# One order of work in each slot on all engines, and one bias product per dense unit: a graph kernel on one Trainium2 core

## The chip, the cores and the metric

The kernel runs on one core of a Trainium2 chip. The metric is the device time of one execution in microseconds; the median of three runs of the kernel before is 1408.05 us (1407.2 to 1410.7). Less is better.

## What is computed

200,000 edges run between 12,500 nodes of 128 features. `dst` is sorted; its density is that of a squared uniform draw, so low nodes have many edges, high nodes few. Two layers follow, each with a residual and a layer norm:

```python
# layer 0
h    = x @ w0
agg  = segment_sum(weight[:, None] * h[src], dst, 12500)
x    = layernorm(x + relu(agg + b0))
# layer 1
agg  = segment_sum(edge_attr_128, dst, 12500)
hid  = relu(concat([x, agg], 1) @ W1.T + b1)      # 256 wide
x    = layernorm(x + hid @ W2.T + b2)
```

## The kernel before

**Groups and slots.** The edges are cut into 391 groups of 512. The first 124 groups are the head (many edges on few nodes), the other 267 are worked on one by one, one in each slot: `NS` = 267 slots, then nine more (`SLOTS_ALL` = 276) that only finish the dense part. Five engines run the same sequence of slots, each its own program in its own order; semaphores tie them together.

**What a slot does with its own group.** GpSimd fetches the 512 source rows of `x` with four indirect DMAs of 128 rows (`gather`, L801) into a ring of five slots (`ROWS_RING`); the gather of slot i waits until the sum products of slot i - 5 are done (`near_ready`). SP loads the edge features into a ring of four and those of a head group into a ring of two, each after `near_ready` of the slot whose buffer it takes. VectorE makes one-hot matrices (`make_onehot`, L872 and L875) and places (`make_place`, L882), ScalarE multiplies the one-hots by the edge weights (`weigh`, L1362). TensorE forms the sums of 32 nodes for each quarter (`near`, L1601, L1607 for a head group's features, L1613 for the gathered rows: the last one raises `near_ready`). ScalarE copies them out of PSUM (`copy_near`, L1371). In the next slot TensorE moves them to their places in a window of nodes (`place`, L1581, L1583, L1591), and VectorE adds the window to the running sums (`add_group`, L1128, and L1135, L1149).

**Head tiles.** Layer 0's head edges don't gather rows. For each of 496 tiles of 128 head edges VectorE builds lanes and keys (`make_keys`, L1103 and L1107, up to three tiles ahead), TensorE multiplies them (`tile`, L1626: one or two pieces of three bf16 matmuls each), ScalarE copies the result into a matrix A (`copy_tile`, L1387), VectorE adds the column that two tiles share (`add_tile`, L1118). Products of A with `x` held in SBUF (`contract`, L1641) give the head's sums; between tiles TensorE does a share of them.

**Dense units.** Three blocks of 128 nodes form a unit, 33 units in all (the last has two blocks). Once its sums are complete a unit goes through stages in successive slots: `z` (L1652 bias product, L1653 main product), residual and moments (VectorE, L1190, L1168, L1172), deviation (ScalarE, L1393), normalising (L1182), transposes (L1668), `hidden` (L1661, L1678), relu (L1406), `y` (L1686 bias product, L1688 main products), residual, norm and store. A bias product is a bf16 matmul that adds the bias, split in three bf16 parts, to every row.

**What sets the order.** A planner in Python (`beside`) decides before the launch which tiles and products each slot holds (`tiles_in`, `products_in`), from slot 11 to slot 243, by costs written by hand. Within a slot the order is written out by hand on each engine. On TensorE it is: placing of the slot before, sum products, then for each tile a share of the dense head products followed by the tile, then the stages of dense units. On ScalarE: weights, copy of the sums, small work, dense work, copies of the tiles. On VectorE: one-hots, places, norms, additions of the group before, small work, residuals, then keys and additions of the tiles.

## Time and profile before

| | us |
|---|---|
| median of three timed runs | 1408.05 |
| lowest and highest | 1407.2, 1410.7 |
| the profiled execution | 1412.1 |
| its span, first to last instruction | 1410.3 |
| mean granted clock of TensorE | 0.943 of full speed |

The profile is one execution. Its page has a line of busy time for each engine; a group of instructions is one source line on one engine, with its busy time, the mean of one, and what ended the idle time ahead of it. "issue" is idle time that nothing in the profile ended. Matmuls overlap, so that their durations add up to more than the time they take. The granted clock is 1.00 at 2.4 GHz and 0.50 at 1.2 GHz. Idle time before an instruction names the engine whose semaphore came last, even where it cost nothing.

### The profile page before, as it was taken

How to read it: one execution, taken by the hardware profiler on the slowest of the kernel's cores; microseconds unless marked ns; L12 is line 12 of the kernel's file. 1: busy time of each engine (PE TensorE's matmuls, PEld its weight loads, DVE VectorE, ACT ScalarE, POOL GpSimd, SP SyncE). 2: the span in 40 equal slices, each digit the busy share in tenths (PEclk: the TensorE clock that was granted, in tenths of full speed). 3: DMA queues.
4: the chain of work that ended last, by engine and by line, in shares of the span. 5: the costliest groups of instructions: out<-in, count | busy, mean ns of one | idle time of the engine just before them, and what ended most of it. 6: DMA issues, size and time to landing. Idle time of an engine off the chain costs nothing.

```text
span 1410.3 us, 42353 instructions
## 1 busy us (share of the span) xinstructions
PE 1261.6 (89%) x14442; PEld 892.9 (63%) x14442; DVE 1001.7 (71%) x3458; ACT 777.6 (55%) x2349; POOL 1053.3 (75%) x1073
## 2 busy tenths in 40 slices
PE   3578899998898999999999999999999999999775
PEld 2355567665666766666676676675676677768554
DVE  5797678887765886568868676867767866774344
ACT  7836455656463565545646565655655655654332
POOL 7777777777777777777777777777777777777771
PEclk9556999999999999999999999999999999999988
DMA  6476756555555555555533334343343433334431
GB/s 202 121 200 184 209 170 173 159 159 150 159 155 151 153 161 161 148 161 157 152 110 107 106 112 115 112 110 109 106 113 107 111 109 110 106 110 117 116 110 31
DMA packets 217719, 190.87 MB, mean 135 GB/s; under 512 B 25347, under 2 KB 183025, under 8 KB 217505
## 3 DMA queue, kind: packets, MB, share of 16 engines
q1 hardware_dynamic: 181908, 116.05, 27.8%
q0 software_dynamic: 34144, 70.00, 19.0%
q8 instruction: 120, 1.97, 0.6%
q10 hardware_dynamic: 1452, 2.10, 0.5%
q14 instruction: 95, 0.77, 0.2%
HBM read 181.64 MB, written 6.40 MB: 133 GB/s over the span
## 4 chain that ended last, share of the span: by engine, by line
PE 42%; POOL 27%; issue 11%; DMA 7%; DVE 6%; ACT 5%; SPq 3%; ACTq 1%; DVEq 0%
POOL rows L801 27%; PE chunk_ps L1641 11%; PE tile_ps L1626 11%; DMA rows<-in_x_dram,src_s 4%; PE near_ps L1601 3%; DMA head_attr<-in_attr_dram 2%; PE near_ps L1613 2%; PE dense_ps L1661 2%; PE group_ps L1591 2%; PE dense_ps L1688 2%; PE dense_ps L1678 2%; PE group_ps L1581 2%; SPq L697 1%; PE dense_ps L1653 1%; ACT weighted L1362 1%
## 5 line engine op out<-in xcount | busy, mean ns | idle before, releaser
L801 POOL DMA_INDIRECT rows<-in_x_dram,src_s x1067 | 1052.2, 986 | 326.2 <-issue 316.8
L1387 ACT ACTIVATE big<-tile_ps 128x294 f32 (+3 forms) x716 | 312.4, 465 | 211.4 <-PE tile_ps L1626 178.7
L1626 PE MATMUL tile_ps<-keys,lanes 128*128 128x392 bf16 (+3 forms) x2148 | 403.8, 321 | 26.2 <-DVE keys L1107 14.2
L1362 ACT ACTIVATE weighted<-onehot,weight_s 128x32 f32<-128x32 f32 x1068 | 255.1, 310 | 178.6 <-DVE onehot L875 172.2
L1641 PE MATMUL chunk_ps<-big 128*64 128x128 f32 x4508 | 332.7, 284 | 0.0
L1103 DVE SCALAR_TENSOR_TENSOR lanes<-ramp,lane_t,parts_t 128x384 bf16<-128x384 f16 x496 | 301.6, 608 | 7.2 <-PE tile_ps L1626 6.7
L1641 PEld LDWEIGHTS chunk_ps<-big 128*64 128x64 f32 x4508 | 241.9, 138 | 91.9 <-issue 91.9
L1626 PEld LDWEIGHTS tile_ps<-keys,lanes 128*128 128x128 bf16 x2148 | 179.2, 100 | 184.4 <-issue 79.8
L1118 DVE TENSOR_TENSOR big<-big,tile_ps 128x98 f32 x473 | 156.0, 330 | 142.3 <-ACT big L1387 132.0
L1371 ACT ACTIVATE staged<-near_ps 128x256 f32<-128x256 f32 (+1 forms) x267 | 113.1, 424 | 193.2 <-PE near_ps L1613 187.0
L1128 DVE TENSOR_TENSOR area<-area,group_ps 128x128 f32 (+11 forms) x267 | 86.5, 324 | 180.2 <-PE group_ps L1591 178.7
L1107 DVE TENSOR_SCALAR keys<-ramp,key_t 128x196 bf16<-128x196 f16 (+7 forms) x496 | 187.1, 377 | 0.0
L1613 PE MATMUL near_ps<-rows,weighted 128*32 128x128 f32 x2136 | 115.2, 289 | 49.5 <-DMA rows<-in_x_dram,src_s 44.8
L1581 PEld LDWEIGHTS group_ps<-places,staged 128*128 128x128 f32 x534 | 93.3, 202 | 56.1 <-ACT staged L1371 30.9
L1581 PE MATMUL group_ps<-places,staged 128*128 128x68 f32 (+11 forms) x534 | 102.5, 276 | 24.0 <-ACT staged L1371 23.8
L1601 PE MATMUL near_ps<-attr_sb,onehot 128*32 128x128 f32 x2136 | 119.0, 297 | 4.7 <-DMA attr_sb<-in_attr_dram 4.7
L1591 PE MATMUL group_ps<-places,staged 128*128 128x68 f32 (+11 forms) x534 | 113.3, 296 | 0.0
L1613 PEld LDWEIGHTS near_ps<-rows,weighted 128*32 128x32 f32 x2136 | 64.0, 115 | 63.6 <-issue 45.1
L875 DVE TENSOR_TENSOR onehot<-iota,local_s 128x128 f32<-128x128 f32 x267 | 75.7, 284 | 17.0 <-PE near_ps L1613 9.2
L1591 PEld LDWEIGHTS group_ps<-places,staged 128*128 128x128 f32 x534 | 86.6, 204 | 0.0
L882 DVE TENSOR_SCALAR places<-iota,place_s 128x64 f32<-128x64 f32 (+11 forms) x267 | 76.3, 286 | 0.0
L1607 PE MATMUL near_ps<-head_attr,attr_onehot 128*32 128x128 f32 x992 | 53.5, 290 | 9.9 <-DMA head_attr<-in_attr_dram 9.8
(206 smaller groups left out, 1072.2 us busy)
## 6 DMA issues: line engine op xcount, KB each, us to landing
attr_sb<-in_attr_dram SPq DMA_DIRECT2D x1032, 64.0 KB
head_attr<-in_attr_dram SPq DMA_DIRECT2D x124, 256.0 KB
rows<-in_x_dram,src_s POOLq DMA_INDIRECT x1067
big<-in_x_dram SPq DMA_DIRECT2D x13, 448.0 KB
out_dram<-hT SPq DMA_DIRECT2D x30, 192.0 KB
attr_sb<-in_attr_dram SPq DMA_DIRECT2D x8, 256.0 KB
plane_i<-in_dst_dram ACTq DMA_DIRECT2D x1, 780.0 KB, 6.5
plane_i<-in_src_dram SPq DMA_DIRECT2D x1, 780.0 KB, 6.6
```

Of the source, the lines that this page charges most:

```text
L801: pool.indirect_dma_start(rows[:, i % ROWS_RING, c, :], None, x, bass.IndirectOffsetOnAxis(ap=src_s[:, i, c:c + 1], axis=0)).then_inc(gath ...
L1103: V.scalar_tensor_tensor(lanes[:, k % TILE_RING, :, :], ramp[:, 0:P].unsqueeze(1).to_broadcast([P, PARTS, P]), lane_t[:, g, s:s + 1], part ...
L1107: V.tensor_scalar(keys[:, k % TILE_RING, 0:n], ramp[:, 0:n], key_t[:, g, s:s + 1], None, ALU.is_equal).then_inc(keys_ready, 1)
L1118: V.tensor_tensor(to, to, tile_ps[first_piece[k] % TILE_BANKS][:, 0:BLOCKS], ALU.add).then_inc(tile_added, 1)
L1362: ins = S.activation(weighted[:, i % 2, s, :], onehot[:, i % 2, s, :], ACT.Copy, scale=weight_s[:, i, s:s + 1])
L1387: S.activation(A[:, half_of[c], :, bass.ds(at + (node + skip), n - skip)], product[:, :, skip:n], ACT.Copy).then_inc(tile_copied, 1)
L1581: T.matmul(group_ps[:, P:P + w], staged[:, b, 0, :], places[:, b, 0:w], start=True, stop=True)
L1591: T.matmul(group_ps[:, 0:w], staged[:, b, 1, :], places[:, b, 0:w], start=True, stop=True).then_inc(group_ready, 1)
L1601: T.matmul(near_ps[NEAR * s:NEAR * (s + 1), 0:D], onehot[:, b, s, :], attr_sb[:, i % ATTR_RING, s, :], start=True, stop=True)
L1613: ins = T.matmul(near_ps[NEAR * s:NEAR * (s + 1), D:2 * D], weighted[:, b, s, :], rows[:, i % ROWS_RING, s, :], start=True, stop=True)
L1626: ins = T.matmul(tile_ps[v % TILE_BANKS][:, 0:n * BLOCKS], lanes[:, k % TILE_RING, r, :], keys[:, k % TILE_RING, node * BLOCKS:(node + n) ...
L1641: ins = T.matmul(chunk_ps[CHUNK * k:CHUNK * (k + 1), 0:D], A[:, half_of[c], 2 * pair + k, 0:CHUNK], x_res[:, 2 * pair + k, :], start=(pair ...
```

## The change

It does three things. On TensorE the first tile of a slot runs between the placing and the sum products; the other tiles follow the sum products as before, each now ahead of its share of the head products and not behind it. On ScalarE the copy of that first tile comes ahead of the copy of the sums, and on VectorE its keys and its addition come ahead of the small work and the dense residuals. In `z` and `y` one bias product covers the whole unit: its moving operand repeats the 128 bias columns once for each block, with a step of zero, so that a bias matmul has 384 columns (256 in the last unit) and there is one instead of three (two).

```diff
--- before.py
+++ after.py
@@ -1207,9 +1207,18 @@
                 wait(dve, u.store, u.stored)
                 normalise(1, u, u.x2, x2_ready)
 
-            made = 0
+            made = [0]
             bases = attr_bases = None
             shift_for = shifts_of(dve)
+
+            def add_tiles(first, end):
+
+                for k in range(first, end):
+                    while made[0] < min(TILES, k + TILE_RING):
+                        make_keys(made[0])
+                        made[0] += 1
+                    add_tile(k, shift_for(tile_seq[k]))
+
             dve.wait_ge(area_zeroed, 1)
             for i in range(SLOTS_ALL):
                 if i + 1 < NS:
@@ -1236,6 +1245,8 @@
                         make_chunk_place(chunk_in[i + 1])
                     if i in chunk_in:
                         add_chunk(chunk_in[i])
+                if i < NS:
+                    add_tiles(tiles_in[i][0], min(tiles_in[i][0] + 1, tiles_in[i][1]))
                 if i == 0:
                     turn_dst()
                 if 1 <= i <= 2:
@@ -1279,11 +1290,7 @@
                         dve.wait_ge(x_loaded, 16 * X_LOADS)
                     residual_0(unit(unit_at[i - 1]))
                 if i < NS:
-                    for k in range(*tiles_in[i]):
-                        while made < TILES and made < k + TILE_RING:
-                            make_keys(made)
-                            made += 1
-                        add_tile(k, shift_for(tile_seq[k]))
+                    add_tiles(tiles_in[i][0] + 1, tiles_in[i][1])
 
             wide = of_wide(dve)
             with dve.If(wide > 0):
@@ -1472,12 +1479,23 @@
                 S.activation(chunk_staged[:, :], chunk_ps[:, 0:D], ACT.Copy).then_inc(chunk_copied, 1)
 
             shift_for = shifts_of(act)
+
+            def copy_tiles(first, end):
+
+                for k in range(first, end):
+                    if k == 0:
+                        act.wait_ge(shifts_ready, 1)
+                    if k in first_of_half:
+                        act.wait_ge(A_zeroed, first_of_half[k])
+                    copy_tile(k, shift_for(tile_seq[k]))
+
             for i in range(SLOTS_ALL):
                 if i + 1 < NS:
                     if i + 1 == EARLY:
                         act.wait_ge(weight_ready, SLOTS)
                     weigh(i + 1)
                 if i < NS:
+                    copy_tiles(tiles_in[i][0], min(tiles_in[i][0] + 1, tiles_in[i][1]))
                     copy_near(i)
                 if i == 0:
                     act.wait_ge(dst_loaded, 16 * (2 + FILLS))
@@ -1512,12 +1530,7 @@
                 if i - 4 in unit_at:
                     relu(unit(unit_at[i - 4]), 0)
                 if i < NS:
-                    for k in range(*tiles_in[i]):
-                        if k == 0:
-                            act.wait_ge(shifts_ready, 1)
-                        if k in first_of_half:
-                            act.wait_ge(A_zeroed, first_of_half[k])
-                        copy_tile(k, shift_for(tile_seq[k]))
+                    copy_tiles(tiles_in[i][0] + 1, tiles_in[i][1])
                 if i - 1 in unit_at:
                     deviate(0, unit(unit_at[i - 1]))
                 if i - 6 in unit_at:
@@ -1643,14 +1656,18 @@
                 if lo < hi == PAIRS:
                     ins.then_inc(chunk_ready, 1)
 
+            def bias_of_blocks(layer, n):
+
+                return bias_parts[:, layer, :].unsqueeze(1).to_broadcast([P, n, D])
+
             def z(u):
 
                 wait(pe, sums_added, u.need)
                 wait(pe, s_ready[1], u.through)
+                T.matmul(u.ps[0][:, 0:u.nb * P], unit_rows[:, :], bias_of_blocks(0, u.nb), start=True, stop=False)
                 for c in range(u.nb):
                     to = u.ps[0][:, c * P:(c + 1) * P]
-                    T.matmul(to, unit_rows[:, :], bias_parts[:, 0, :], start=True, stop=False)
-                    ins = T.matmul(to, u.sums0[:, c * P:(c + 1) * P], w0_sb[:, :], start=False, stop=True)
+                    ins = T.matmul(to, u.sums0[:, c * P:(c + 1) * P], w0_sb[:, :], start=False, stop=(c == u.nb - 1))
                 ins.then_inc(z_ready, 1)
                 for k in range(HALVES):
                     if apart(u, k):
@@ -1681,17 +1698,20 @@
             def y(u):
 
                 pe.wait_ge(hT_ready, HALVES * u.before + HALVES)
+                T.matmul(u.ps[4][:, 0:u.nb * P], unit_rows[:, :], bias_of_blocks(1, u.nb), start=True, stop=False)
                 for c in range(u.nb):
                     to = u.ps[4][:, c * P:(c + 1) * P]
-                    T.matmul(to, unit_rows[:, :], bias_parts[:, 1, :], start=True, stop=False)
                     for k in range(HALVES):
                         ins = T.matmul(to, u.hT[:, k, c * P:(c + 1) * P], w2_sb[:, k, :], start=False,
-                                       stop=(k == HALVES - 1))
+                                       stop=(c == u.nb - 1 and k == HALVES - 1))
                 ins.then_inc(y_ready, 1)
 
             for i in range(SLOTS_ALL):
                 if 0 < i <= NS:
                     place(i - 1)
+                first, end = tiles_in[i] if i < NS else (0, 0)
+                if first < end:
+                    tile(first)
                 if i < NS:
                     near(i)
                 if i == 1:
@@ -1705,12 +1725,12 @@
                     pe.wait_ge(bias_ready, 1)
                 if i < NS:
 
-                    (c, lo, hi), (first, end) = products_in[i], tiles_in[i]
+                    c, lo, hi = products_in[i]
                     shares = max(1, end - first)
                     for k in range(shares):
+                        if k > 0:
+                            tile(first + k)
                         contract(c, lo + (hi - lo) * k // shares, lo + (hi - lo) * (k + 1) // shares)
-                        if first + k < end:
-                            tile(first + k)
                 if i in unit_at:
                     z(unit(unit_at[i]))
                 if i - 2 in unit_at:
```

## Rows read from the trace of the kernel before

**Rows 1.** the page's part 1: busy us, share of the span, instructions.
```profile
PE 1261.6 (89%) x14442; PEld 892.9 (63%) x14442; DVE 1001.7 (71%) x3458; ACT 777.6 (55%) x2349; POOL 1053.3 (75%) x1073
```

**Rows 2.** gathers: by line, one line's view, waits (us, times, longest).
```profile
L801 POOL DMA_INDIRECT rows<-in_x_dram,src_s x1067 | 1052.2, 986 | 326.2 <-issue 316.8 <-PE near_ps L1613 8.2 <-DMA src_s<-in_src_dram 1.2
...
L801 POOL DMA_INDIRECT rows<-in_x_dram,src_s x1067: 941/947/1632, 3.0 to 1379.2; - x178
...
POOL rows L801 <- issue: 316.8, 1039, 0.3
POOL rows L801 <- PE near_ps L1613: 8.2, 27, 0.3
```

**Rows 3.** timeline (start us, us, engine, line): slots 32 and 37; tiles.
```profile
185.47 0.40 PE L1613 MATMUL near_ps<-rows,weighted 128*32 128x128 f32 x8
...
195.25 0.94 POOL L801 DMA_INDIRECT rows<-in_x_dram,src_s  x1 [0.30 <-issue]
...
500.80 3.91 PE L1626 MATMUL tile_ps<-keys,lanes 128*128 128x392 bf16 x12
...
506.06 2.17 PE L1626 MATMUL tile_ps<-keys,lanes 128*128 128x392 bf16 x12
```

**Rows 4.** stretch by engine: busy (x starts), clock, DMA; one wait.
```profile
200.00:1300.00 1100.00, 1045.50 (x12369) 743.59 (x12370) 806.50 (x2771) 622.41 (x1893) 840.43 (x852) 0.99 0.47 131
...
PE near_ps L1613 <- DMA rows<-in_x_dram,src_s: 44.8, 40, 3.7
```

**Rows 5.** waits, one line's view, by line: tile additions, copied sums.
```profile
DVE big L1118 <- ACT big L1387: 132.0, 151, 4.5
...
L1118 DVE TENSOR_TENSOR big<-big,tile_ps x473: 266/332/394, 78.1 to 1277.0; 128x98 f32 x158
...
L1371 ACT ACTIVATE staged<-near_ps 128x256 f32<-128x256 f32 (+1 forms) x267 | 113.1, 424 | 193.2 <-PE near_ps L1613 187.0 <-issue 5.3
```

**Rows 6.** timeline: gathers (L801) and VectorE's keys and one addition.
```profile
257.86 1.33 POOL L801 DMA_INDIRECT rows<-in_x_dram,src_s  x1 [0.30 <-PE near_ps L1613]
259.49 1.29 POOL L801 DMA_INDIRECT rows<-in_x_dram,src_s  x1 [0.30 <-issue]
...
258.28 0.42 DVE L1107 TENSOR_SCALAR keys<-ramp,key_t 128x784 bf16<-128x784 f16 x1
259.11 0.34 DVE L1118 TENSOR_TENSOR big<-big,tile_ps 128x98 f32 x1 [0.41 <-ACT big L1387]
...
259.88 0.42 DVE L1107 TENSOR_SCALAR keys<-ramp,key_t 128x784 bf16<-128x784 f16 x1
...
512.35 0.94 POOL L801 DMA_INDIRECT rows<-in_x_dram,src_s  x1 [0.30 <-issue]
...
512.00 0.42 DVE L1107 TENSOR_SCALAR keys<-ramp,key_t 128x784 bf16<-128x784 f16 x1
...
513.10 0.42 DVE L1107 TENSOR_SCALAR keys<-ramp,key_t 128x784 bf16<-128x784 f16 x1
```

**Rows 7.** GpSimd alone in four stretches: busy (x starts), clock, DMA.
```profile
200.00:300.00 100.00, 76.79 (x77) 1.00 0.57 161
700.00:800.00 100.00, 76.00 (x79) 0.98 0.39 109
200.00:1290.00 1090.00, 832.86 (x844) 0.99 0.47 132
1290.00:1379.00 89.00, 67.39 (x71) 0.88 0.40 112
```

**Rows 8.** timeline of the tail: layer 0's products, the last gather.
```profile
1380.92 0.22 PE L1652 MATMUL dense_ps<-bias_parts,unit_rows 128*128 128x128 bf16 x1 [1.34 <-DVE s L1197]
1380.97 0.44 PE L1653 MATMUL dense_ps<-w_sb,area 128*128 128x128 f32 x2
1381.25 0.22 PE L1652 MATMUL dense_ps<-bias_parts,unit_rows 128*128 128x128 bf16 x1
...
1379.25 0.94 POOL L801 DMA_INDIRECT rows<-in_x_dram,src_s  x1 [0.30 <-issue]
```

## The prediction

> **What bounds the kernel now.** I read four views in this order. The first part of the page makes TensorE look like the bound: 1261.6 of the span's 1410.3 us, 89%, while GpSimd shows 1053.3 us, 75% [rows 1]. The second view is that of one line, GpSimd's row gathers, with the list of waits. It turns the picture round. 1067 gathers run from 3.0 to 1379.2 us. Before 1039 of them GpSimd idles for 0.3 us that no engine causes. Before 27 of them a product of TensorE is named, but again with 0.3 us at most [rows 2]. So no gather ever waited: a gather takes 0.99 us, the fixed gap 0.30 us, and 1067 x 1.29 = 1377 us is the whole stretch from 3.0 to the end of the last gather at 1380.2. The rest, 30.1 us, is a tail. "Idle <-PE" there is the last releaser's name, not a loss.
>
> Third, how near is a gather to waiting? Gathers of slot i+5 wait for the sum products of slot i. The tightest place I found is slot 32: its products end at 185.47 + 0.40 = 185.87 us, and the first gather of slot 37 starts at 195.25 us, 9.4 us later [rows 3]. TensorE may fall 9.4 us further behind before GpSimd stops even once. Fourth, TensorE between 200 and 1300 us: 1045.5 of 1100 us busy at a granted clock of 0.99, so 54.5 us spare in 212 slots [rows 4]; over the run it waits 44.8 us for gathered rows [rows 4], which is the sign of an engine that has caught up with GpSimd.
>
> The time is thus made of three terms: the length of a gather (942 ns at best, 947 median, 1632 at worst [rows 2]), 1067 gaps of 0.30 us, and the tail.
>
> **The change, part by part.** (1) One tile moves ahead of the sum products on TensorE. No instruction is added or removed. The products of the slot end later by one tile. A tile of two pieces is 6 of the 12 matmuls that take 2.17 us at the full clock, so 1.1 us, and 6 of 12 in 3.91 us at half clock, so 2.0 us [rows 3]. Who sees it: GpSimd's gathers five slots on (9.4 us of room become 7.4), and SP's loads four slots on for the edge rows and two slots on for the head rows (a slot is 5.16 us, so 10.3 us of room for the latter; a load that comes late delays TensorE, which has the same 7.4 us). On the path to the end: 0. If the cover is gone, each microsecond of it is a microsecond of time.
>
> (2) ScalarE copies the first tile before it copies the sums. Queued behind that copy is the copy of the sums (424 ns on average [rows 5]), and behind that the placing products of the next slot. When the copy runs, TensorE still does the sum products; and after them comes a share of the dense products or the next tile. By the planner's arithmetic 197 slots hold tiles: 114 three, 71 two, 12 one, and only 5 of those with one (all before slot 18) have no product behind it. So the copy stays covered; uncovered it would cost about 0.5 us a slot of TensorE's time (bounds 0 and 5 x 0.5 = 2.5 us, inside the room). 0 on the path.
>
> (3) VectorE makes the keys of a later tile and adds the first tile before it does residual and moments of a dense unit. Behind its new wait (for ScalarE's copy) stand those two, then ScalarE's deviation and, two slots later, the transposes. The dense stages lie whole slots apart, and TensorE has room. 0 on the path.
>
> (4) But VectorE touches GpSimd, and this is where the sum can move. A gather that starts at 257.86 us, with a keys instruction beginning 0.42 us into it, lasts 1.33 instead of 0.95 us. The next starts at 259.49, keys begin 0.39 us in, and it lasts 1.29. Where the keys begin 0.75 us into the gather of 512.35, that gather lasts 0.94 [rows 6]. So it costs 0.34 to 0.38 us when keys begin near 0.4 us of a gather, and nothing when they begin late in it. The stage without tiles confirms it from the other side: 67.39 us for 71 gathers, 0.949 each, against 832.86 for 844, 0.987 each, from 200 to 1290 us [rows 7]. The excess over 0.947 is (1052.2 - 1067 x 0.947) = 42 us of the run's time [rows 2, 7].
> What does the new order do to it? With no wait, keys follow keys by 1.1 us (512.00 to 513.10) and step through the harmless part; after a wait of 0.41 us before an addition the next keys came 1.60 us later (258.28 to 259.88) and hit [rows 6]. VectorE waits 151 times, 132.0 us, for a copied tile before an addition [rows 5]. If half of these are first tiles, now copied sooner by the 0.7 us or more of the sum products, up to 75 waits go; if half of the keys behind them had hit, that is 75 x 0.5 x 0.35 = 13 us less. But the wait can return before the second tile, which now comes after sum products and dense share: up to 114 slots x 0.5 x 0.35 = 20 us more. Neither end has more for it than the other. What the trace gives as a scatter of the same work: 76.79 us for 77 gathers in one window, 76.00 for 79 in another [rows 7], 0.997 and 0.962, or 2.7 us in 78 gathers. Half of this, 1.3 us per window, adds up over eleven windows as the root, about 4 us. I take -1.5 us, since the wait that goes is one that each tile slot can have, with a scatter of 4 us.
>
> Here the Trainium skill speaks, page SBUF — State Buffer, section "Who interferes with whom": VectorE in a two-port mode and GpSimd exclude each other, and "Whoever issues first gets the shared pair for the whole instruction". The row differs in this: the gather of 257.86 began first and yet it was the one lengthened, while the keys kept 0.42 us [rows 6]. By the page's order of issue the gathers would not have been lengthened there at all, term (4) would be 0 and the sum 1407.9 us; by the rows they are lengthened, and the rows decide.
>
> (5) One bias product per unit and layer. A narrow bias product advances the queue by little: in the tail, a block of layer 0 takes 1381.25 - 1380.92 = 0.33 us, and the first main product starts 0.05 us after the bias [rows 8]. Two of three go: 2 x 0.055 = 0.11 us less. The one left is three times as wide; the nearest row is a bf16 tile matmul of 392 columns, 2.17/12 = 0.18 us instead of 0.055 [rows 3], so 0.12 us more if nothing hides under it, 0 if the next weight loads do. Net per stage between 0.11 us saved and 0.01 lost; with 33 units and 2 stages 0 to 7 us of TensorE's time, hidden behind GpSimd like the rest. Six such stages lie in or just ahead of the tail: 0 to 0.7 us. I take 0.2, nearer to nothing, as where TensorE had been idle the wide product must stream in full.
>
> (6) The tail. The last gather starts at 1379.25 us [rows 8], and the span ends at 1410.3. No tile is left after slot 243, so the new order doesn't touch it; only (5) does.
>
> **The sum** is made against the profiled execution: 1412.1 us, which is the span of 1410.3 and 1.8 around it; the median of the three timed runs is 4.05 us lower, 1408.05. Span: 1410.3 - 1.5 (gathers) - 0.2 (tail) = 1408.6; with the 1.8 us 1410.4; at the level of the median 1406.4. I give 1406.5 us.
>
> **The rivals.** A: TensorE is the bound after all, as its 89% suggests [rows 1]. Then the tile ahead of the sums fills the 44.8 us in which it waits for rows, and the bias gives up to 7: about 1365 us. Against it: no gather waits over 0.3 us [rows 2], and rows can't come sooner than they are gathered. 4%.
> B: fewer collisions than I count, the wait before the first addition being the main source of hits: 5 to 13 us less, 1395 to 1403, 1399 as its value. For it: the 1.60 us step that hit twice [rows 6]. Against: the scatter of 4 us is as large. 22%.
> C, on the slower side: the wait moves to the second tile, whose addition now stands behind sum products and a dense share, and the third keys start 1.6 us after the second, in the harmful part. It decides from about 16 more hits than now (16 x 0.35 = 5.6 us, which eats my 1.5 and the 0.3%), of 20 us at most: 1415 us. For it: three tiles stand in 114 of the 197 slots. Against: VectorE is often behind TensorE, so there is no wait at all (151 in 473 additions [rows 5]). 13%.
> D: the copy of the sums is uncovered, 0.5 us in each of 197 slots, 98 us against 54.5 us of room [rows 4, 5]: 1450 us. Against it: something follows the sum products in all but 5 slots. 3%.
>
> **How the numbers follow.** The forecast case (collisions changed by no more than the scatter) has 58%, A 4, B 22, C 13, D 3. A measurement of this kernel can tell about 0.3%, 4.2 us, from no change. Faster by more: A and B, 0.26. Within: 0.58. Slower by more: C and D, 0.16. The range of 8 in 10 takes the scatter of 4 us (1406.5 less 5 and plus 5) and reaches into B and C by about 1 us each: 1400.5 to 1412.5 us.
>
> **What would show it.** Gathers still with idle times of 0.3 us only, none above: step one holds; any longer idle before them refutes (1). The mean of a gather between 0.982 and 0.990 us: (4) as I put it; under 0.980 is B, over 0.992 is C. TensorE's waits for rows lower and the sum products one tile later in each slot. 66 bias products of 384 or 256 columns in place of 196, the block of layer 0 at about 0.28 us. A tail of 29.5 to 30.5 us; a different tail would mean that the half-clock stretches fell elsewhere.

## The result and the profile after

| | before | after |
|---|---|---|
| median of 20 runs each, us | 1408.97 | 1406.12 |
| lowest and highest | 1405.49, 1412.12 | 1401.77, 1409.54 |
| the profiled execution | 1412.1 | 1406.57 |
| its span | 1410.3 | 1404.8 |
| first gather to end of the last | 1377.2 | 1373.8 |
| tail behind it | 30.1 | 27.9 |

The ratio is 0.9978, 95% interval 0.9968 to 0.9989: 2.85 us less, and the 0.3% that a measurement of this kernel can tell is not reached. The two profiled executions are 5.5 us apart, twice as much as the medians. The one of before lies 3.1 us above its median and the one of after 0.4 us, so almost half of what the two traces show against each other is the choice of executions.

The page of after, parts 1 and 5, answers to [rows 1] and [rows 2]:

```profile
PE 1255.4 (89%) x14312; PEld 868.7 (62%) x14312; DVE 997.0 (71%) x3458; ACT 771.8 (55%) x2349; POOL 1050.0 (75%) x1073
...
L801 POOL DMA_INDIRECT rows<-in_x_dram,src_s x1067 | 1048.8, 983 | 326.2 <-issue 318.3
...
L1103 DVE SCALAR_TENSOR_TENSOR lanes<-ramp,lane_t,parts_t 128x384 bf16<-128x384 f16 x496 | 301.6, 608 | 0.0
...
L1107 DVE TENSOR_SCALAR keys<-ramp,key_t 128x196 bf16<-128x196 f16 (+7 forms) x496 | 188.1, 379 | 0.0
```

One line's view (least, median and longest ns, first and last start) and the list of waits (us, times, longest) of after:

```profile
L801 POOL DMA_INDIRECT rows<-in_x_dram,src_s x1067: 940/944/1597, 3.1 to 1375.9; - x178
```

```profile
DVE area L1128 <- PE group_ps L1604: 231.0, 132, 7.1
...
POOL rows L801 <- issue: 318.3, 1044, 0.3
...
DVE big L1118 <- ACT big L1394: 75.9, 85, 5.1
...
PE near_ps L1626 <- DMA rows<-in_x_dram,src_s: 46.0, 37, 3.4
...
PE group_ps L1594 <- ACT staged L1378: 28.2, 18, 4.1
...
POOL rows L801 <- PE near_ps L1626: 6.7, 22, 0.3
```

Still 1067 gathers with 0.3 us ahead of each and never more. VectorE waits for a copied tile 85 times, 75.9 us, where it waited 151 times, 132.0 us [rows 5]. TensorE's waits for gathered rows are 46.0 us beside 44.8 [rows 4]. Nothing of that reached GpSimd. GpSimd in four stretches (length, busy us, starts in brackets, clock, DMA share, GB/s), as in [rows 7]:

```profile
200.00:300.00 100.00, 76.83 (x77) 1.00 0.58 162
700.00:800.00 100.00, 76.25 (x78) 1.00 0.39 109
200.00:1290.00 1090.00, 831.79 (x848) 0.99 0.48 133
1290.00:1376.00 86.00, 64.97 (x70) 0.90 0.41 111
```

Beside tiles a gather takes 831.79 / 848 = 0.981 us, against 0.987 before; without tiles (64.97 - 0.12) / 69 = 0.940, the window's end leaving 0.12 us of the last one. The median gather is 944 ns in this execution and 947 ns in that of before. Those 3 ns times 1067 are 3.2 of the 3.4 us by which the stretch of gathers is shorter. What lies above the median is 41.6 us after and 41.7 us before: the collisions did not change.

The timeline of after (start us, us, engine, line): the new order, the first gather of slot 36, and the dense products of the tail:

```profile
182.11 0.42 PE L1604 MATMUL group_ps<-places,staged 128*128 128x68 f32 x2
182.36 0.41 PE L1639 MATMUL tile_ps<-keys,lanes 128*128 128x196 bf16 x3
182.71 0.43 PE L1614 MATMUL near_ps<-attr_sb,onehot 128*32 128x128 f32 x8
182.95 0.40 PE L1620 MATMUL near_ps<-head_attr,attr_onehot 128*32 128x128 f32 x8
183.17 0.40 PE L1626 MATMUL near_ps<-rows,weighted 128*32 128x128 f32 x8
...
191.89 0.94 POOL L801 DMA_INDIRECT rows<-in_x_dram,src_s  x1 [0.30 <-issue]
...
1376.52 0.32 PE L1667 MATMUL dense_ps<-bias_parts,unit_rows 128*128 128x384 bf16 x1 [1.21 <-DVE s L1197]
1376.68 0.83 PE L1670 MATMUL dense_ps<-w_sb,area 128*128 128x128 f32 x6
1377.34 0.33 PE L1701 MATMUL tile_ps<-bias_parts,unit_rows 128*128 128x384 bf16 x1
1377.51 1.50 PE L1705 MATMUL tile_ps<-w_sb,big 128*128 128x128 f32 x12
1378.84 0.37 PE L1594 MATMUL group_ps<-places,staged 128*128 128x104 f32 x2
```

The tile of 182.36 stands between placing and sum products, as the change says. The `z` stage is 1377.34 - 1376.52 = 0.82 us, the `y` stage 1.50. In before's timeline the same two stages ran from 1380.92 to 1381.91, 0.99 us, and on to the placing of 1383.58, 1.67 us:

```profile
1381.58 0.22 PE L1652 MATMUL dense_ps<-bias_parts,unit_rows 128*128 128x128 bf16 x1
1381.63 0.44 PE L1653 MATMUL dense_ps<-w_sb,area 128*128 128x128 f32 x2
1381.91 0.22 PE L1686 MATMUL tile_ps<-bias_parts,unit_rows 128*128 128x128 bf16 x1
...
1383.58 0.37 PE L1581 MATMUL group_ps<-places,staged 128*128 128x104 f32 x2
```

### The profile page after: what moved, and what is told of

It reads as the page before. It is cut to its first block, busy times and chain, and to the rows that moved or that the text cites. A ratio compares the mean times of both kernels' runs of the same rounds, so it can differ in the third digit from the quotient of the medians.

```text
span 1404.8 us, 42093 instructions
## 1 busy us (share of the span) xinstructions
PE 1255.4 (89%) x14312; PEld 868.7 (62%) x14312; DVE 997.0 (71%) x3458; ACT 771.8 (55%) x2349; POOL 1050.0 (75%) x1073
## 3 DMA queue, kind: packets, MB, share of 16 engines
q1 hardware_dynamic: 181908, 116.05, 27.9%
## 4 chain that ended last, share of the span: by engine, by line
PE 40%; POOL 28%; issue 12%; DVE 9%; DMA 5%; ACT 5%; DVEq 1%; ACTq 1%
POOL rows L801 28%; PE chunk_ps L1654 11%; PE tile_ps L1639 10%; DMA rows<-in_x_dram,src_s 3%; PE near_ps L1614 3%; PE dense_ps L1678 2%; PE group_ps L1594 2%; PE near_ps L1626 2%; PE group_ps L1604 2%; PE dense_ps L1695 2%; DMA head_attr<-in_attr_dram 2%; PE dense_ps L1705 2%; DVE keys L1107 1%; DVE stats L1168 1%; DVE lanes L1103 1%
## 5 line engine op out<-in xcount | busy, mean ns | idle before, releaser
L801 POOL DMA_INDIRECT rows<-in_x_dram,src_s x1067 | 1048.8, 983 | 326.2 <-issue 318.3
L1103 DVE SCALAR_TENSOR_TENSOR lanes<-ramp,lane_t,parts_t 128x384 bf16<-128x384 f16 x496 | 301.6, 608 | 0.0
L1639 PEld LDWEIGHTS tile_ps<-keys,lanes 128*128 128x128 bf16 x2148 | 193.3, 103 | 143.4 <-issue 44.1
L1128 DVE TENSOR_TENSOR area<-area,group_ps 128x128 f32 (+11 forms) x267 | 86.7, 325 | 239.0 <-PE group_ps L1604 231.0
L1118 DVE TENSOR_TENSOR big<-big,tile_ps 128x98 f32 x473 | 155.1, 328 | 84.5 <-ACT big L1394 75.9
L1594 PE MATMUL group_ps<-places,staged 128*128 128x68 f32 (+11 forms) x534 | 107.8, 286 | 28.2 <-ACT staged L1378 28.2
L1604 PE MATMUL group_ps<-places,staged 128*128 128x68 f32 (+11 forms) x534 | 113.2, 295 | 0.0
L1614 PEld LDWEIGHTS near_ps<-attr_sb,onehot 128*32 128x32 f32 x2136 | 43.0, 110 | 69.6 <-issue 57.5
```

What stands on the lines that cost most here:

```text
L801: pool.indirect_dma_start(rows[:, i % ROWS_RING, c, :], None, x, bass.IndirectOffsetOnAxis(ap=src_s[:, i, c:c + 1], axis=0)).then_inc(gath ...
L1103: V.scalar_tensor_tensor(lanes[:, k % TILE_RING, :, :], ramp[:, 0:P].unsqueeze(1).to_broadcast([P, PARTS, P]), lane_t[:, g, s:s + 1], part ...
L1118: V.tensor_tensor(to, to, tile_ps[first_piece[k] % TILE_BANKS][:, 0:BLOCKS], ALU.add).then_inc(tile_added, 1)
L1594: T.matmul(group_ps[:, P:P + w], staged[:, b, 0, :], places[:, b, 0:w], start=True, stop=True)
L1604: T.matmul(group_ps[:, 0:w], staged[:, b, 1, :], places[:, b, 0:w], start=True, stop=True).then_inc(group_ready, 1)
L1614: T.matmul(near_ps[NEAR * s:NEAR * (s + 1), 0:D], onehot[:, b, s, :], attr_sb[:, i % ATTR_RING, s, :], start=True, stop=True)
```

## The experiments

All comparisons are with the kernel before on the same chip. The ratio is not quite that of the two medians shown beside it; where a gain is given for e1, e2 or e3 it is taken from the ratio.

| kernel | median us (runs) | ratio to before | 95% |
|---|---|---|---|
| first chip, before | 1411.35 (29) | | |
| e1_bias_only | 1410.12 (11) | 0.9996 | 0.9987 to 1.0005 |
| e2_order_only | 1409.01 (12) | 0.9983 | 0.9973 to 0.9994 |
| e3_both | 1408.95 (12) | 0.9982 | 0.9972 to 0.9992 |
| second chip, before | 1408.54 (19) | | |
| e4_before_3gathers | 1353.37 (4) | 0.9614 | 0.9593 to 0.9636 |
| e5_after_3gathers | 1349.36 (4) | 0.9590 | 0.9571 to 0.9609 |
| e6_before_nokeys | 1406.45 (10) | 0.9980 | 0.9962 to 0.9997 |
| e7_after_nokeys | 1403.66 (10) | 0.9968 | 0.9954 to 0.9983 |
| third chip, before | 1407.90 (19) | | |
| e8_before_lanes | 1390.12 (4) | 0.9878 | 0.9862 to 0.9895 |
| e9_after_lanes | 1387.83 (4) | 0.9857 | 0.9841 to 0.9874 |
| e10_before_ring3 | 1409.74 (10) | 1.0019 | 1.0006 to 1.0033 |
| e11_after_ring3 | 1409.35 (10) | 1.0014 | 1.0001 to 1.0028 |
| fourth chip, before | 1409.03 (11) | | |
| e12_after_lanes_attr | 1403.69 (6) | 0.9959 | 0.9943 to 0.9975 |

And what all the gathers of each profiled execution add up to. "Above the median" is the sum over 1067 gathers (801 in e4 and e5) of what each took beyond the median one, "waits" what they stood idle beyond 0.3 us each.

| | stretch of gathers | tail | median ns | above the median | waits |
|---|---|---|---|---|---|
| before | 1377.2 | 30.1 | 947 | 41.7 | 0 |
| after | 1373.8 | 27.9 | 944 | 41.6 | 0 |
| e1, e2, e3 | 1374.0, 1375.2, 1375.4 | 29.0, 30.9, 28.5 | 944, 944, 947 | 41.8, 43.0, 39.9 | 0 |
| e4, e5 | 1309.6, 1303.3 | 38.2, 38.5 | 944, 944 | 35.2, 29.4 | 275, 275 |
| e6, e7 | 1374.0, 1376.5 | 27.0, 28.5 | 944, 944 | 41.9, 44.3 | 0 |
| e8, e9 | 1356.1, 1354.6 | 28.9, 28.8 | 944, 944 | 24.0, 21.8 | under 1 |
| e10, e11 | 1375.7, 1375.9 | 27.8, 28.9 | 944, 944 | 42.4, 39.6 | 1.1, 4.1 |
| e12 | 1371.4 | 28.3 | 945 | 17.7 | 20.7 |

**Which part of the change acts (e1, e2, e3).** e1 is the kernel before with the wide bias products alone, e2 has the new order with the narrow ones, e3 is the whole change once more.

```diff
# e1, against before (y alike)
+                T.matmul(u.ps[0][:, 0:u.nb * P], unit_rows[:, :], bias_of_blocks(0, u.nb), start=True, stop=False)
...
-                    T.matmul(to, unit_rows[:, :], bias_parts[:, 0, :], start=True, stop=False)
```

> The order of before, one bias product per unit and layer. My theory: the gathers' stretch doesn't move (their excess over the shortest common length stays at 42 us, give or take 3), and the whole gain of the change, about 2 us, lies in the tail behind the last gather, where the bias products stand on the chain: a tail near 28 us instead of 30.1, time 1.5 to 2.5 us below before. Rival (the order makes the gain): tail 30 us and no difference from before.

> The new order with three bias products per unit and layer. My theory: within 1 us of before, tail 30 us, as no tile is left in the slots of the tail; the excess of the gathers 42 us, give or take 3. Rival (the order makes the gain, by fewer hits of keys on gathers): 2 to 3 us below before, the gathers' excess under 39 us.

> The changed kernel unaltered, on the same chip as the two halves. My theory: 1.5 to 3 us below before, tail 28 us, gathers' excess 42 us. If the median length of a gather is the same in all profiles of this chip, the 3 ns that stood between the two first profiles (947 and 944 ns) belong to the execution and not to the change; rival: 944 ns again with the new order and 947 with the old.

Measured by the ratios: the bias alone 0.6 us less with no change inside its interval (1.2 us by the medians), the order alone 2.4 us, both 2.5 us. The gain that is clear of zero goes with the order, and not with the bias products, as I had thought after seeing the shorter tail. But the interval of e1 reaches down to 1.8 us less and overlaps that of e2, so a smaller share for the bias products is not excluded. Nor do the traces say where the gain sits. The order alone has 43.0 us above the median and a tail of 30.9, neither lower than before's; the whole change has 39.9 and 28.5. Over all executions with the full set of gathers the tail runs from 27.0 to 30.9 us without a pattern by kernel, and the median gather is 944 or 947 ns, so one profile of each kernel can't place 2.4 us.

**Is GpSimd the bound (e4, e5)?** One gather in four is left out, so that a quarter of the rows is zero, in the kernel before and in the changed one.

```diff
-                for c in range(SLOTS):
+                for c in range(SLOTS - 1):
...
-                pe.wait_ge(gathered[i % ROWS_RING], 64 * (i // ROWS_RING) + 16 * rows_in)
+                pe.wait_ge(gathered[i % ROWS_RING], 48 * (i // ROWS_RING) + 16 * rows_in)
```

> The kernel before with the fourth gather of each slot left out (its rows stay zero, so a quarter of the gathered sums of layer 0 is missing). My theory, GpSimd sets the pace: a slot of gathers now takes 3 x 1.29 = 3.87 us instead of 5.16, below TensorE's own work, so TensorE becomes the bound: the time falls by 50 to 90 us, to about 1320 to 1360, and gathers now wait for the sum products by whole microseconds. Rival, TensorE is the bound already: the time stays within 10 us of before.

> The changed kernel with the fourth gather of each slot left out (same part missing). My theory: here, where TensorE sets the pace, the change shows what it is worth: the bias products up to 7 us and a few us of waits for keys and additions, so 5 to 20 us below the same cut of the kernel before, against 3 us in the full kernels. Rival, the change saves TensorE nothing: no difference between the two cuts.

266 gathers fewer are 266 x 1.29 = 343 us less of GpSimd's work, and the time falls by 55 us (e4). The list of waits of e4, then of e5:

```profile
POOL rows L801 <- PE near_ps L1614: 335.6, 219, 4.3
POOL rows L801 <- issue: 176.8, 580, 0.3
```

```profile
POOL rows L801 <- PE near_ps L1627: 339.6, 231, 4.5
```

Now 219 gathers wait for sum products, up to 4.3 us. So the full kernel is bound by its gathers, by a margin of some 55 us, and behind them comes TensorE. (The margin is rather more than 55: both cut kernels also zero the rows that are left out, and their first gathers wait for that, 5.8 us in e4 and 5.0 in e5.) With TensorE as the bound the change is worth 1353.37 - 1349.36 = 4.0 us, less than the 5 us at which I had begun to count: the whole change is small on TensorE too.

**Do the keys lengthen the gathers (e6, e7)?** The keys instruction is issued for the first three tiles only; all later tiles reuse their keys. The lanes instruction signals in its place.

```diff
-                n = nodes_of_tile(t) * BLOCKS
-                V.tensor_scalar(keys[:, k % TILE_RING, 0:n], ramp[:, 0:n], key_t[:, g, s:s + 1], None, ALU.is_equal
-                                ).then_inc(keys_ready, 1)
+                n = COUNT
+                if k < TILE_RING:
+                    ins = V.tensor_scalar(keys[:, k % TILE_RING, 0:n], ramp[:, 0:n], key_t[:, g, s:s + 1], None,
+                                          ALU.is_equal)
+                ins.then_inc(keys_ready, 1)
```

> The kernel before with the keys made for the first three tiles only and kept for all others (493 keys instructions left out, so the head sums of layer 0 are those of wrong keys). My theory: the hits of keys on gathers go, the gathers' excess falls from 42 to about 15 us and the time by 25 us, give or take 5, though GpSimd's program is untouched. Rival, the long gathers are no matter of VectorE: excess and time unchanged.

> The changed kernel with the same keys instructions left out. My theory: also 25 us below its full form, and 1 to 3 us below the same cut of the kernel before, all of it in the tail, since no hit is left that the order could move. Rival (the order gains by fewer hits): no difference between the two cuts.

```profile
L801 POOL DMA_INDIRECT rows<-in_x_dram,src_s x1067 | 1049.1, 983 | 326.2 <-issue 314.5
```

By this row of e6's page (part 5) a gather takes 983 ns without keys, and 41.9 us lie above the median, beside 41.7 with them. The time is 0.9980 of before's, 2.8 us less, where I had expected 25. By my reading of [rows 6] that sum was the keys' doing and had to shrink. The theory falls. I then looked at what else VectorE ran at 257.86 us in the trace of before (VectorE, then GpSimd around 511):

```profile
257.75 0.61 DVE L1103 SCALAR_TENSOR_TENSOR lanes<-ramp,lane_t,parts_t 128x384 bf16<-128x384 f16 x1
...
259.36 0.61 DVE L1103 SCALAR_TENSOR_TENSOR lanes<-ramp,lane_t,parts_t 128x384 bf16<-128x384 f16 x1
...
512.58 0.61 DVE L1103 SCALAR_TENSOR_TENSOR lanes<-ramp,lane_t,parts_t 128x384 bf16<-128x384 f16 x1
```

Ahead of the keys stands the lanes instruction (L1103), which reads `ramp` and `parts_t`, two inputs in SBUF. At 257.75 it began 0.11 us before the gather of 257.86, and ran to 258.36, 0.50 us into it; the gather lasted 1.33 us, 0.38 too long. At 259.36 it began 0.13 us before that of 259.49 and ended 0.48 us into it: 0.35 too long. At 512.58 it began 0.23 us after the gather of 512.35 [rows 6], which took 0.94. The same holds along all gathers of before. Where lanes began between 0.51 and 0.09 us ahead of a gather, the gather was longer by the end of the lanes less 0.12 us (ends 0.20, 0.30, 0.42, 0.52 us into it: 75, 170, 295, 393 ns); with a few exceptions, where they began 0.08 us ahead or later, nothing. Lanes that began ahead of a gather and ran past its first 0.16 us stood beside 143 gathers of before, 111 of them lengthened, 24.6 of the 41.7 us; beside 140 of after, 23.9 us; and beside 168 of e6, 32.3 us. So in e6 the lanes took back what the keys had given up, and the sum did not change. That gathers which keys no longer lengthened slid under the next lanes is my reading of these counts.

**Lanes with one SBUF input (e8, e9).** Three shorter instructions of 128 columns, each with its factor as a scalar of the partition, take the place of one that reads a second operand. Nothing is left out.

```diff
-                V.scalar_tensor_tensor(lanes[:, k % TILE_RING, :, :],
-                                       ramp[:, 0:P].unsqueeze(1).to_broadcast([P, PARTS, P]), lane_t[:, g, s:s + 1],
-                                       parts_t[:, :, g, s:s + 1].to_broadcast([P, PARTS, P]), ALU.is_equal, ALU.mult)
+                for r in range(PARTS):
+                    V.tensor_scalar(lanes[:, k % TILE_RING, r, :], ramp[:, 0:P], lane_t[:, g, s:s + 1],
+                                    parts_t[:, r, g, s:s + 1], ALU.is_equal, ALU.mult)
```

> The kernel before with the lanes of each tile made by three instructions that read one tensor each (with two scalars per partition) and not by one that reads two tensors; keys unaltered, the result the same. New theory, after the runs without keys: a gather is lengthened when VectorE is inside an instruction with two inputs from SBUF, the lanes above all, about 0.12 us after the gather's start, and goes on when that ends. Then the gathers' excess falls from 42 us to 5 to 15 and the time by 25 to 35 us, to 1375 to 1385, and TensorE is close to being the bound. First theory (the keys do it): excess about 42 us as before. Third (any busy VectorE does it): excess about 30 us or more.

> The changed kernel with the same three lane instructions. New theory: 25 to 35 us below its full form; with GpSimd faster, TensorE's room is used up in places, so the new order with one bias product shows a little more of its worth, 2 to 6 us below the same lanes in the order of before. First theory: no difference from the full form.

The gathers of e8 by line, then of e9:

```profile
L801 POOL DMA_INDIRECT rows<-in_x_dram,src_s x1067 | 1031.2, 966 | 326.0 <-issue 318.8
```

```profile
L801 POOL DMA_INDIRECT rows<-in_x_dram,src_s x1067 | 1029.0, 964 | 326.9 <-issue 318.8
```

The time falls by 17.8 us (e8), and what lies above the median from 41.7 to 24.0, by 17.7: one is the other. Both are less than I had expected (25 to 35 us of time, 5 to 15 us left above the median), as other hits grew: 24.6 us of lanes went and 6.9 came back. Part of what is left in e8 has a source that can now be seen by itself, keys and gathers of e8's timeline (VectorE, GpSimd, twice):

```profile
315.49 0.42 DVE L1107 TENSOR_SCALAR keys<-ramp,key_t 128x784 bf16<-128x784 f16 x1
...
315.54 1.18 POOL L801 DMA_INDIRECT rows<-in_x_dram,src_s  x1 [0.30 <-issue]
```

The keys began 0.05 us before the gather, ran 0.37 us into it, and it took 0.23 us more. 52 gathers of e8 met keys that began ahead of them and ran past their first 0.16 us, all 52 were lengthened, by 115 ns on average where the keys had 116 ns left to run beyond 0.13 us: 6.0 us. So the keys do collide, when they come first; what I had read in [rows 6], keys that begin 0.4 us into a gather, does nothing.

The new lanes are not harmless either. Two gathers of e8 had the second of a pair of them begin 0.13 us ahead (VectorE, GpSimd, twice):

```profile
1136.84 0.57 DVE L1104 TENSOR_SCALAR lanes<-ramp,lane_t,parts_t 128x128 bf16<-128x128 f16 x2
1137.18 0.94 POOL L801 DMA_INDIRECT rows<-in_x_dram,src_s  x1 [0.30 <-issue]
...
606.58 0.53 DVE L1104 TENSOR_SCALAR lanes<-ramp,lane_t,parts_t 128x128 bf16<-128x128 f16 x2
606.93 1.00 POOL L801 DMA_INDIRECT rows<-in_x_dram,src_s  x1 [0.30 <-issue]
```

In the second pair the lanes ended 0.18 us into the gather, which took 0.06 us more, by the same rule as beside the old lanes. In the first the gather kept its 0.94 us, and the lanes ended later, 0.23 us in. Of 89 gathers of e8 with a new lanes instruction begun 0.09 to 0.17 us ahead, 40 were lengthened by over 15 ns, and beside 44 others it was the lanes instruction that ended 0.22 to 0.23 us in, whenever it had begun. As such an instruction takes 0.31 us and not 0.61, it can seldom hold a gather for long.

Around 305 us of e9 the third kind shows, the one-hots, which also have two inputs in SBUF:

```profile
303.30 0.78 DVE L1104 TENSOR_SCALAR lanes<-ramp,lane_t,parts_t 128x128 bf16<-128x128 f16 x3
...
304.39 0.91 DVE L1104 TENSOR_SCALAR lanes<-ramp,lane_t,parts_t 128x128 bf16<-128x128 f16 x3
...
305.53 0.28 DVE L872 TENSOR_TENSOR attr_onehot<-iota,local_h 128x128 f32<-128x128 f32 x1
305.73 0.28 DVE L875 TENSOR_TENSOR onehot<-iota,local_s 128x128 f32<-128x128 f32 x1
...
304.33 0.94 POOL L801 DMA_INDIRECT rows<-in_x_dram,src_s  x1 [0.30 <-issue]
305.58 1.24 POOL L801 DMA_INDIRECT rows<-in_x_dram,src_s  x1 [0.30 <-issue]
```

The gather of 304.33 takes 0.94 us beside new lanes that began after it; they took 0.91 us for three, and those of 303.30 took 0.78. That of 305.58 meets the one-hots of 305.53 and takes 1.24, 0.30 too long. The first of the two one-hots ended only 0.23 us into it. It is the second, begun 0.15 us after the gather but directly behind the first, whose end (306.01, 0.43 us in) accounts for the 0.30.

**One-hots as well (e12).** e9, and the one-hots of the head groups (L872) as four instructions with one input in SBUF.

```diff
-                    V.tensor_tensor(attr_onehot[:, a % 2, :, :],
...
+                    for s in range(SLOTS):
+                        V.tensor_scalar(attr_onehot[:, a % 2, s, :], iota[:, 0:NEAR], local_h[:, a, s:s + 1], None,
+                                        ALU.is_equal)
```

> The changed kernel with three lane instructions (as the run before it of this kind) and, besides, the one-hots of the head groups made by four instructions that read one tensor each and not by one that reads two; the result is the same. Theory (two inputs from SBUF are what lengthens a gather): of the 22 us of excess that the lanes left, the 5 us under this instruction go, 15 to 18 stay, time 1382 to 1386. Price: each small instruction takes VectorE about 0.2 us, so 4 x 0.2 - 0.2 = 0.6 us more in each of 124 slots, 74 us in a stretch where VectorE is 81% busy. Rival: this load delays keys and additions, TensorE falls behind by more than its room, and the time is the same or above 1388 with gathers that wait.

```profile
L801 POOL DMA_INDIRECT rows<-in_x_dram,src_s x1067 | 1026.1, 962 | 346.5 <-issue 310.7
...
296.81 0.94 POOL L801 DMA_INDIRECT rows<-in_x_dram,src_s  x1 [2.12 <-PE near_ps L1626]
```

The page's row and one gather of e12's timeline. Above the median lie 17.7 us, 4.1 less than in e9. But the time is 0.9959 of before's where e9's is 0.9857: 1.0%, some 14 us, more. Gathers wait again, 34.4 us with 46 behind sum products, the one of 296.81 for 2.12 us, 20.7 us in all beyond the fixed gap. VectorE's busy time over 110 to 690 us shows why, in e9 and then in e12:

```profile
110.00:690.00 580.00, 472.57 (x2089) 0.97 0.56 167
```

```profile
110.00:690.00 580.00, 500.25 (x2366) 0.96 0.55 163
```

277 more instructions and 27.7 us more work in 580 us: 500.25, 86%. VectorE becomes late, TensorE after it (its waits for keys and for the addition of a tile go from 26.0 and 11.4 us in e9 to 33.2 and 14.9), and the gathers at last. The cure that gave 4 us on the gathers cost 18 elsewhere. That is the rival that I had set beside the forecast.

**Less room (e10, e11).** The ring of gathered rows is cut from five slots to three, in the kernel before and the changed one.

```diff
-ROWS_RING = 5
+ROWS_RING = 3
```

> The kernel before with a ring of three slots for the gathered rows in place of five. A gather then waits for the sum products of three slots back, 10.3 us less room: of 9.4 us at the tightest place nothing is left, and 5 us at the median. Theory (the ring holds off TensorE's lag): gathers wait in a few stretches, 5 to 20 us in all, time 1413 to 1430. Rival (the room is no matter): no gather waits, time as before.

> The changed kernel with a ring of three slots. Here the tile ahead of the sum products costs room: the products end about 0.5 to 2 us later in their slot, so gathers wait more than in the same ring with the order of before, 2 to 15 us more in time. Rival (TensorE's order is neutral even at a tight ring): no difference, or the 3 us of the full kernels.

The list of waits of e10, then of e11 (us, times, longest):

```profile
POOL rows L801 <- PE near_ps L1613: 9.4, 27, 0.9
```

```profile
POOL rows L801 <- PE near_ps L1626: 12.3, 27, 2.1
```

Longest waits 0.9 and 2.1 us; beyond the fixed 0.3 us they sum to 1.1 and 4.1 us, fewer than the 5 to 20 that I had expected in e10. The arithmetic of the room comes out at the tightest place: two slots less are 10.3 us less, 9.4 - 10.3 = -0.9 us against a wait of 0.6 in e10, and 8.3 - 10.3 = -2.0 against 1.8 in e11. With less room the later sum products of the new order are felt first: the change's lead of 2.5 to 2.9 us is 0.4 here, though the two intervals overlap, and the times alone don't show the loss.

**The versions side by side.** Without keys the changed kernel is 2.8 us faster than the old one, with the new lanes 2.3 us, alone 2.5 to 2.9. In the first two pairs the two intervals overlap, so these are three readings of one direction and not three sizes. The best is e9, the change with the new lanes: 1387.83 us, ratio 0.9857 (0.9841 to 0.9874), 1.4% under the kernel before and 1.2% under what the change alone gives.

## Why the prediction came out as it did

Forecast 1406.5 us, measured 1406.12, within the 0.3% that had 58%. The bound held; two steps missed, (4) in its cause and (5) in its size. That the two numbers lie 0.4 us apart is luck: the forecast took 1.5 us off a level of 1408.05, for fewer collisions that did not come, and the change took 2.85 off one of 1408.97, with the order, by a way that my sum does not hold.

**The bound** was right: no gather waits in before, after, e1, e2 or e3. The likeliest case rested on it, and e4 shows the margin, 55 us. Rival A, TensorE as the bound, is out; even there the change gives 4.0 us and not 44.8. (Its terms, 44.8 and up to 7 us off 1408, give 1356 to 1363 us and not the 1365 that I wrote.)

**Step (1), the tile ahead of the sums.** Right. Slot 31's sum products now end at 183.57, and the first gather of slot 36, at 191.89 us, stands 8.3 us behind them, beside 9.4 at the place that was tightest before [rows 3]. No gather waited. That this cover is real and that the tile draws on it is what e11 shows.

**Steps (2) and (3), ScalarE and VectorE.** Nothing on the path, as forecast. Placing waits for copied sums somewhat longer, 28.2 us in all, and VectorE for the placed group 231.0 us (23.8 and 178.7 before), but no gather felt it. That TensorE's waits for rows would fall was wrong (46.0 beside 44.8): the order of TensorE's work changed, while the pace of the rows, set by GpSimd, did not. Rival D, an uncovered copy of the sums, did not come.

**Step (4), VectorE beside the gathers.** The sum of 42 us was right (41.7), the instruction was not, and the -1.5 us did not come. "It costs 0.34 to 0.38 us when keys begin near 0.4 us of a gather" took the instruction that stood in the rows beside the long gathers, and not the one before it, which had begun ahead of the gather. In its place the runs show: an instruction with two inputs in SBUF, or the keys, that began before the gather and still runs 0.12 us into it. e6 ruled the keys out as the main cause, and e8 took 17.7 us off by changing the lanes alone. The waits for copied tiles went from 151 to 85 as the step said, and the collisions stayed (143 gathers met lanes before, 140 after), since the new order shifts VectorE's work against gathers that come every 1.25 us without making it less. Rivals B and C, fewer and more hits, both lived on a change of this sum, which is 0.1 us. The mean gather of 0.983 us lies in the band of 0.982 to 0.990 that I had named, but by the 3 ns of the median and not by hits.

The Trainium skill, page SBUF — State Buffer, section "Who interferes with whom", says that a VectorE instruction with two SBUF inputs contends with a GpSimd instruction that reads SBUF, and that whoever issues first holds the pair for the whole instruction. I wrote ahead of the result that the row of 257.86 differed from the order of issue; it does not. The trace agrees with both sentences: lanes begun 0.11 us before the gather held it, 0.38 us, and lanes begun 0.23 us after it did not. Two inputs in SBUF are not the whole of it, as keys and the new lanes have one and held gathers too. For those the sentence that I quoted ahead of the result, on a two-port mode, may be the one that bears; in which mode they ran no run shows.

**Step (5), the bias products.** The mechanism was right, the size was not. I had a narrow bias product cost 0.055 us, read from the start of the next main product, and "0.11 saved to 0.01 lost" per stage. The timelines show 0.17 us saved in each: 0.99 to 0.82 us and 1.67 to 1.50. (Over all 33 units the two stages take 10.8 us less, from the first bias product to the end of the last main product.) The wide product takes 0.16 us (1376.52 to 1376.68), as estimated from the tile's columns, but two mains take 0.22 (six in 0.66), so that of a block's 0.33 us the narrow bias took 0.11. Over 66 stages that is 11 us of TensorE, above the 7 us that I gave as the most; it is hidden behind GpSimd, and e1 shows what is left of it: 0.6 us, with zero in its interval. Why only 4.0 us of the whole change arrive where TensorE is the bound (e4, e5) no run separates.

**Step (6), the tail.** Forecast 29.5 to 30.5 us, 27.9 in after's profile. It says little: the tail was 27.0 to 30.9 over all the kernels with the full set of gathers. What the order gives, 2.4 us in e2, has no term in my sum; I had -1.5 us for it in step (4), for a reason that did not hold. Where it sits stays open.

## What to carry to other kernels

Look for the engine whose work has a fixed pace and no waits, not for the highest share: 75% bounded this kernel and 89% did not, and a new order of work on the other engines gave 2.4 us of 1408. When an instruction is longer at times, look first at what the other engine had running when it started, then at what followed that without a break, and take each away before you price it. A cure that adds instructions to a neighbour near its limit (e12) can cost four times what it gives.

## What the runs showed of the hardware

An indirect gather of 128 rows takes 944 or 947 ns by execution, plus a gap of 0.30 us. What lengthens it is, for the most part, what VectorE began before it and still runs 0.12 us in; for lanes and keys the gather then grew by the whole time to that instruction's end. What begins later has no effect, even where it runs for 0.61 us, unless it follows directly behind another VectorE instruction that reached up to the gather's start or past it: 27 gathers of e8, 8.6 of its 24.0 us, end as keys or one-hots begun 0.00 to 0.27 us after the start would have them.

Not every busy VectorE does it. Of the gathers of before that met an instruction begun 0.09 us or more ahead and still running 0.16 us in, all 103 with lanes and all 51 with keys were over 15 ns longer, and none of the 58 with an addition that has one input in PSUM (L1118, L1128, L1190, L1197). Keys begun 0.01 to 0.08 us ahead lengthened 2 of 20 gathers in before but 17 of 18 in e8, behind the new lanes; why, I can't say. The rule held for lanes and one-hots (two inputs in SBUF) and for keys (one input, fp16 to bf16, up to 784 columns: 52 of 52 in e8). Of the 41.7 us of before lanes had 24.6, keys 5.4, one-hots 5.6. The new lanes, 128 columns with two scalars per partition, ran 0.16 us into 164 gathers of e8 and lengthened them by 9 ns on average. They are not exempt, as the two gathers of e8 above show; what spares the gathers, as I read it, is that the instruction is short, and that it often ends late in their place. 372 of the 1488 took over 8 ns longer than their median of 0.308 us, up to 0.57, and 280 of those ended 0.96 to 1.00 us after the start of a gather, the way of the three of 304.39, which end at 305.30. Three of them take 0.64 to 0.67 us up to the next instruction (303.30 to 303.94 and 304.39 to 305.06 in e9), where the single one took 0.53 (257.75 to 258.28).

Taking one kind of hit away shifts the phase of all later work: in e6 the lanes met 168 gathers in place of 143, which made up for the keys that were gone. Two kernels whose gathers pass VectorE's work at different moments are compared by the sum over all gathers, not by a stretch.
